# Order of the two matrix products in the expert stages of a transformer block kernel

### What is the reference?

```python
B, L, D, FF, E, K = (4, 256, 128, 512, 8, 2)
CAP = math.ceil(1.25 * B * L * K / E)            # 320 slots for an expert
topk_prob, topk_idx = jax.lax.top_k(softmax(x @ gate_w.T + gate_b), K)
for c in range(K):
    ...                                          # pos: place of the token in its expert, first come
    xbuf = zeros.at[buf_idx].set(x, mode='drop') # dropped beyond CAP
    xb = xbuf.reshape(E, CAP, Dm)
    hmid = relu(einsum('ecd,edf->ecf', xb, W1) + b1[:, None, :])
    yb = einsum('ecf,efd->ecd', hmid, W2) + b2[:, None, :]
    y = y + yb.reshape(n_slots, Dm)[buf_idx] * (prb * keep)[:, None]
x = x + attention_a(layernorm(x)); x = x + mixture(layernorm(x))
x = x + attention_b(layernorm(x)); x = x + mixture(layernorm(x))
```

### Which lines change?

Each expert's second product now follows its own first layer. Between the two stand the transpositions of the next expert, on TensorE; on VectorE the bookkeeping of the next expert (`take`) stands there. The wait for all hidden values ahead of the second product becomes four waits in its first tile, one ahead of each chunk. ScalarE, GpSimd and the loads keep their order.

```diff
@@ VectorE, experts
             take(0)
-            hidden(0)
             for e in range(E):
+                hidden(e)
                 if e + 1 < E:
                     take(e + 1)
-                    hidden(e + 1)
                 weigh(e)
@@ TensorE, experts
             tokens(0)
-            hidden(0)
-            tokens(1)
             for e in range(E):
                 n, par = e + k * E, e % 2
+                hidden(e)
                 if e + 1 < E:
-                    hidden(e + 1)
+                    tokens(e + 1)
                 need(pe, f_ye, 2 * n)
-                pe.wait_ge(f_hA, n * 2 + 2)
-                pe.wait_ge(f_hD, n * 2 + 2)
                 for n_r, r in enumerate(same_first(e)):
-                    if n_r == RP // 2 + 1 and e + 2 < E:
-                        tokens(e + 2)
                     front, back = halves(e)
                     dst = PS[:, 7, tile(r - front[0])] if n_r < 2 else PS[:, 6, tile(r - back[0])]
                     for c in range(FC):
+                        if n_r == 0:
+                            pe.wait_ge((f_hA, f_hD)[c % 2], n * 2 + c // 2 + 1)
                         ins = mm(dst, hT[:, par, c, tile(r)], w2_sb[:, e, c, :], c == 0, c == FC - 1)
                     if n_r in (1, RP - 1):
                         ins.then_inc(f_y, 1)
```

### Where does the old version spend its time?

How to read it: one execution, slowest core, us unless ns; L and a number is a source line. 1 busy time by engine, 2 the same in 40 slices (tenths; PEclk the granted TensorE clock), 3 DMA queues, 4 the chain that set the end, 5 groups by cost and what they waited for, 6 DMA issues and landing times.

```text
span 648.8 us, 14472 instructions
## 1 busy us (share of the span) xinstructions
PE 523.0 (81%) x4794; PEld 408.7 (63%) x4794; DVE 397.4 (61%) x2318; ACT 333.3 (51%) x743; POOL 319.3 (49%) x401
## 2 busy tenths in 40 slices
PE   5998962089999136999999999999999961899991
PEld 3897951058888122777776677676767640588881
DVE  4797785024444037679897889898888752244431
ACT  5997852022221041678787797878786750222210
POOL 2237677506888700223362737363635044068887
PEclk9998895579999665699999999999999995799996
DMA  3899430124654324234352534343434011246534
GB/s 105 187 311 229 117 89 19 32 78 78 112 70 37 33 63 152 85 109 125 107 149 83 157 110 133 110 122 115 128 110 120 14 55 37 75 77 109 74 34 36
DMA packets 68489, 64.62 MB, mean 100 GB/s; under 512 B 8812, under 2 KB 57573, under 8 KB 68416
## 3 DMA queue, kind: packets, MB, share of 16 engines
q1 hardware_dynamic: 51016, 49.18, 26.5%
q0 software_dynamic: 16336, 13.55, 13.9%
q10 hardware_dynamic: 1064, 0.97, 0.5%
HBM read 35.87 MB, written 30.99 MB: 103 GB/s over the span
## 4 chain that ended last, share of the span: by engine, by line
PE 54%; issue 11%; POOL 10%; DVE 10%; DMA 8%; ACT 4%; SPq 2%; ACTq 0%; POOLq 0%; DVEq 0%
PE PS L1299 48%; PE PS L1296 6%; POOL xbuf L920 5%; DMA qs<-qk_parts 2%; DMA qk_parts<-parts 2%; DMA xbuf<-xr,sidx 2%; DVE junk L1264 2%; POOL out L935 2%; SPq L502 1%; DMA xe<-xbuf 1%; DVE abn L1116 1%; POOL res L966 1%; POOL parts L969 1%; SPq L495 1%; DMA qs<-mpT 1%
## 5 line engine op out<-in xcount | busy, mean ns | idle before, releaser
L920 POOL DMA_INDIRECT xbuf<-xr,sidx x128 | 125.4, 980 | 98.3 <-DVE sidx L1101 64.4
L1264 DVE CUSTOM_DVE_ANT_0 junk<-PS,causal 128x128 bf16<-128x128 f32 (+1 forms) x512 | 152.7, 353 | 32.4 <-PE PS L1299 30.0
L861 ACT ACTIVATE px<-PS 128x768 f32<-128x768 f32 x128 | 102.0, 804 | 12.6 <-PE PS L1299 11.7
L1299 PE MATMUL PS<-qs,ks 75*128 75x256 bf16 (+1 forms) x512 | 98.2, 251 | 1.3 <-DMA qs<-mpT 1.2
L1299 PE MATMUL PS<-ks,qs 72*128 72x128 bf16 (+1 forms) x512 | 85.5, 258 | 7.1 <-DVE mx L1264 4.3
L1299 PE MATMUL PS<-later,ident_b 128*128 128x128 bf16 x512 | 85.8, 222 | 0.0
L1299 PE MATMUL PS<-xeT,w_sb 128*128 128x320 f32 x256 | 78.7, 463 | 3.7 <-issue 2.7
L935 POOL DMA_INDIRECT out<-ye,nums x40 | 63.5, 1587 | 36.4 <-issue 35.2
L935 POOL DMA_INDIRECT acc<-ye,nums x40 | 61.8, 1545 | 37.0 <-DVE ye L1196 23.7
L1299 PE MATMUL PS<-w_sb,hT 128*128 128x128 f32 x640 | 76.2, 275 | 2.5 <-DVE ye L1196 2.5
L1299 PEld LDWEIGHTS PS<-w_sb,hT 128*128 128x128 f32 x640 | 74.8, 192 | 5.1 <-DVE ye L1196 2.9
(11 more groups left out here) (154 smaller groups left out, 956.9 us busy)
## 6 DMA issues: line engine op xcount, KB each, us to landing
ks<-qk_parts SPq DMA_DIRECT2D x31, 288.0 KB
qs<-qk_parts SPq DMA_DIRECT2D x93, 96.0 KB
w_sb<-w SPq DMA_DIRECT2D x24, 256.0 KB, 2.8
qk_parts<-parts SPq DMA_DIRECT2D x32, 192.0 KB, 2.5
xe<-xbuf SPq DMA_DIRECT2D x28, 131.0 KB
xbuf<-fill POOLq DMA_DIRECT2D x2, 1310.0 KB, 15.0
xbuf<-fill SPq DMA_DIRECT2D x2, 1310.0 KB
X<-x SPq DMA_DIRECT2D x16, 128.0 KB, 2.2
```

What stands on the lines that cost most here:

```text
L861: nc.scalar.activation(px[:, n, :, :], PS[:, EXPS + 2 * (n % 2):EXPS + 2 * (n % 2) + 2, 0:SC], ACT.Exp, scale=SCALE).then_inc(e_exp, 1)
L920: nc.gpsimd.indirect_dma_start(out=xbuf[k][s % TOPK], out_offset=bass.IndirectOffsetOnAxis(ap=sidx[:, rp, s:s + 1], axis=0), in_=xr[:, rp, ...
L1264: ins = nc.vector.tensor_tensor_reduce(out=junk[:, half, j, c0:c1], in0=PS[:, SCORES + j % 2, c0:c1], in1=causal[:, c0:c1], scale=1.0, sca ...
L1299: return nc.tensor.matmul(dst, w, x, start=start, stop=stop)
```

### How fast was the old version?

| | before |
|---|---|
| median of three runs | 647.31 us |
| profiled execution, its own time | 650.6 us |
| span of the profile | 648.8 us |
| mean granted TensorE clock | 0.895 of full |
| TensorE (PE) busy | 523.0 us, 81% |
| TensorE weight loads (PEld) busy | 408.7 us, 63% |
| VectorE (DVE) busy | 397.4 us, 61% |
| ScalarE (ACT) busy | 333.3 us, 51% |
| GpSimd (POOL) busy | 319.3 us, 49% |
| GpSimd in 605 to 625 us (second expert stage) | 16.70 of 20 us |
| TensorE in 605 to 625 us | 20.00 of 20 us |
| TensorE in 625 to 649 us (the end) | 8.97 of 24 us |

### Faster or slower?

Faster: a run takes 1.4% less time than it did.

The kernel took 638.77 us (635.12 to 642.14, three runs) against 647.31 us: ratio 0.9856, 95% interval 0.9807 to 0.9906. Timed again, in a second set of runs, it took 635.95 us against 647.94 us: ratio 0.9809, interval 0.9756 to 0.9862. The profiled execution took 635.12 us at a span of 633.3 us.

The account below looks back on a forecast made before the run. It took GpSimd's row of indexed additions, with TensorE close behind, to bound each expert stage from the first addition on. 2 x 5.4 less about 0.5 gave 10.3 us off 647.3: 637.0 us, range 634.5 to 640.5 us.

Parts of the forecast that it names:

- The first addition comes 5.4 us earlier in each stage: Start of each expert stage: expert 0's second product no longer follows expert 1's first layer, so it and GpSimd's first addition start 5.4 us earlier.
- Transpositions and three quarters of the first tile cover the last hidden values, so the stall is at most 0.1 us per expert: TensorE's new seam: about 1.2 us of work against VectorE's some 1.0 us; at most 0.1 us stall per expert.
- The forecast's way to a slower kernel: New seam stalls TensorE 1.2 us for each of 16 experts: 19 us against 11 us gained, near 656 us; chance 0.02.
- Both engines keep one pace, so a stage lasts from GpSimd's first addition on, whatever else moves: Expert stages: GpSimd's additions take at least 9.25 us per expert, TensorE's repeat 9.5 us; first to last addition some 73.8 us.
- Nothing is added to the engines' work: Expert stages: the change adds no work to any engine.
- Half a microsecond given back in total: Stalls at TensorE's new seam give back up to 0.7 us in a stage; the sum takes off about 0.5 us.

### Why was the prediction right?

The main cause: TensorE needs 9.5 us for an expert and GpSimd 9.2 to 9.7 us for its five indexed additions, and in the old order the rows of experts 0 to 6 reached GpSimd one first layer later than they could. The new order brings them forward by one first layer: expert 6's first rows are there 5.4 us sooner after the stage's first transposition, expert 0's first layer left out of both. Expert 7's rows come only 1.9 us sooner, but in the old order they had waited for GpSimd, so the last addition starts over 5 us earlier as well. The two expert stages take 5.1 and 5.6 us less, 10.7 us in all, of the 647.3 us; the medians moved by 8.5 us in one timing and by 12.0 us in another.

- *The first addition comes 5.4 us earlier in each stage.* Right. From the first transposition to the first addition it was 18.46 and 19.38 us and became 12.97 and 12.91 us: 5.5 us in the first stage, and 6.5 us in the second, of which 0.9 us is a first layer that ran for less of its time at the low clock.
- *Transpositions and three quarters of the first tile cover the last hidden values, so the stall is at most 0.1 us per expert.* Right for experts 0 to 6, and this carries the whole gain; expert 7, with no transpositions ahead of its product, stalled 0.31 us. TensorE's repeat went from 9.49 to 9.51 us. With the four waits of the first tile merged into one, and nothing else changed, the repeat became 10.25 us and the kernel took 650.32 us against 635.95 us, and against 647.94 us of the kernel before: all of the gain was gone. The forecast's way to a slower kernel was this one, with a full stall of 1.2 us where the merged wait showed 0.73 us.
- *Both engines keep one pace, so a stage lasts from GpSimd's first addition on, whatever else moves.* The conclusion was wrong, though the sum survived it. With the new order given to expert 0 alone, the first addition came as early as with the whole change, then GpSimd stood idle for 5.88 us, and the kernel took 647.13 us against 647.94 us (ratio 0.9994, interval 0.9961 to 1.0027). GpSimd doesn't bound the stage alone. In the old first stage it stood idle 0.42 to 0.67 us ahead of the rows of experts 1 to 6, so TensorE set the pace there; in the old second stage it ran back to back, but the rows of experts 1 to 6 waited only 1.2 us for their first addition, where rows waited 0.8 us at the least, so it can't run ahead if they come no sooner. The gain needs the rows of all experts up to the sixth earlier. The sum was right because the change does move them.
- *Nothing is added to the engines' work.* Right; the forecast didn't see that idle time of TensorE goes away. With three of five additions left out in both orders, GpSimd is off the path (it stands idle about 6 us ahead of each expert but the last) and the new order is still worth 1.9 us a stage: 0.90 us of idle time at the start and 1.24 us ahead of the last product are gone, 0.31 us came. The other 3.3 and 3.6 us hang on GpSimd's load. In the old order the products of experts 6 and 7 followed each other and their first weighed rows came 6.0 us apart, while GpSimd took 9.4 us for expert 6; expert 7's rows waited 4.6 us for their first addition, and 0.8 us in the new order.
- *Half a microsecond given back in total.* The row of additions grew from 73.6 to 74.1 us in the first stage and stayed at 73.9 us in the second, so 0.5 us. That the size fits is in part luck: of the first stage's 0.5 us some 0.2 us come from a repeat 0.02 to 0.03 us longer, and another 0.2 us from expert 7, which GpSimd reached back to back in the old order (9.29 us after expert 6) and at TensorE's pace in the new one (9.51 us).

What GpSimd's 1.54 us for one addition stands for: the additions landed a median of 3.3 us after their issue, twice the busy time, and the next one was started 0.30 us after the last busy time ended, so the engine doesn't wait for the data. The Trainium skill, Perfetto Trace Analysis, section "DMA Instruction — SWDGE (GPSIMD)", says that such a slice ends when the last descriptor is written and not when the data has moved. The trace agrees, with the landing 3.3 us after the issue. By that the 1.85 us from one addition to the next would be the writing of descriptors and not the memory; no run here parts the two. Leaving out three of five additions took both away, and shortened each stage of the old order by 8.8 us or more (from 92.09 - 6.46 = 85.6 us to 83.09 - 6.25 = 76.8 us in the first).

### What carries over to other kernels?

When two engines pace a loop equally, ask how many steps the producer runs ahead before it hands its first item over: here one step of needless lookahead was paid once a stage, at the loop's end, as late work of the consumer. Shortening the lead for the first item alone brought 0.4 us of 10.7 us; it has to hold for all items, and it helps only if something short (here 0.5 us of transpositions and waits split by chunk) covers the dependency that the lookahead used to hide. Time the seam first: a stall of 0.73 us in each of 8 repeats ate the 5 us that the shorter lead had won.

### What did the runs show of the hardware?

Expert 0's first layer is the same 16 matmul records in all kernels, yet took 6.25 to 6.93 us in the first stage and 6.29 to 7.60 us in the second. The windows show the clock rising inside it, at different moments; before, then after, with the columns window, length, busy us of TensorE, weight loads, VectorE, ScalarE and GpSimd, granted clock, DMA share, GB/s:

```profile
555.00:558.00 3.00, 3.00 (x7) 1.83 (x6) 0.00 (x0) 0.79 (x1) 0.00 (x0) 0.50 0.33 92
558.00:561.00 3.00, 3.00 (x10) 1.98 (x9) 0.89 (x1) 0.35 (x1) 0.00 (x0) 0.70 0.00 0
```

```profile
539.00:546.00 7.00, 1.88 (x6) 1.43 (x7) 0.61 (x5) 0.77 (x2) 0.00 (x0) 0.50 0.41 109
546.00:549.00 3.00, 3.00 (x8) 1.89 (x7) 0.00 (x0) 0.80 (x1) 0.00 (x0) 0.56 0.31 83
549.00:552.00 3.00, 3.00 (x14) 1.99 (x13) 1.11 (x2) 0.79 (x1) 0.00 (x0) 1.00 0.00 0
```

After 12 us of an idle TensorE both start at a granted clock of 0.50 (1.2 GHz); about 6 to 9 us after the first transposition the one kernel has 0.70, a mean of both levels, and the other 1.00 (2.4 GHz). The second profile of the kernel after had 7.52 us in the place of 6.29 us, so this is chance and not the change; over the seven profiles it moves a stage by up to 0.7 us in the first and 1.3 us in the second.

VectorE's small copies took up to 0.50 us instead of 0.16 us where they met an addition on GpSimd. In the kernel after:

```profile
580.57 1.54 POOL L935 DMA_INDIRECT out<-ye,nums  x1 [0.30 <-issue]
...
581.13 0.46 DVE L1166 COPY wgts<-xe 128x2 f32<-128x2 f32 x1
581.20 0.40 DVE L1167 COPY wgts<-xe 128x2 f32<-128x2 f32 x1
```

The Trainium skill, SBUF — State Buffer, section "SBUF: two separate sides", says that GpSimd and a VectorE instruction that works in a two-port mode share a pair of ports as an exclusive lock: the one that starts first keeps it for its whole instruction, and the other blocks. The 0.3 us more agree with a block, but not with one for the whole instruction, for the first copy had ended at 581.59 us and the addition only at 582.11 us. The measurement decides here, and it is the same in all kernels with five additions: of these first copies, those that started up to 0.42 us after an addition's start took 0.16 us, and those that started 0.55 us or more after it all ended 1.01 to 1.05 us after it. It cost nothing here, as VectorE had 0.8 us to spare before its next work.

The other way round, an addition was longer where it started while VectorE was weighing rows (`ye<-ye,wgts`, with both operands in SBUF). In the second stage of the kernel before, this addition started with 0.38 us of the weighing to go:

```profile
592.47 0.56 DVE L1196 TENSOR_TENSOR ye<-ye,wgts 128x384 f32<-128x384 f32 x1
592.65 1.79 POOL L935 DMA_INDIRECT out<-ye,nums  x1 [0.31 <-issue]
```

With 0.49, 0.38, 0.29 and 0.17 us to go additions took 1.94, 1.79, 1.70 and 1.58 us instead of 1.54 us; beside the step before the weighing, which reads PSUM, none was longer. In the old second stage this lengthened one addition of each of the experts 0 to 5 to between 1.73 and 1.94 us, so GpSimd needed 9.4 to 9.7 us for an expert and not 9.2 us. With the new order given to expert 0 alone, no addition of that stage took over 1.6 us, and the stage's rest was 85.66 us against 86.06 us. So some 0.4 us of the second stage's 5.6 us come from how the two engines met, and not from the lead itself. No run moved this meeting alone.
